# Gate and up products of the routed blocks, taken by halves of the input rows

### Which function is being tuned?

```python
def _L2_ffn_ref(x, Wg, W1, W2, W3, Ws1, Ws2, Ws3):
    E, K, H = 8, 2, 352
    xf = x.reshape(-1, c)                      # c = 256
    router = xf @ Wg
    top_logits, idx = jax.lax.top_k(router, K)
    probs = jax.nn.softmax(top_logits.astype(jnp.float32), axis=-1).astype(x.dtype)
    w = jnp.zeros((n, E), x.dtype).at[jnp.arange(n)[:, None], idx].add(probs)
    h = jax.nn.silu(jnp.einsum('tc,ech->eth', xf, W1)) * jnp.einsum('tc,ech->eth', xf, W2)
    y = jnp.einsum('eth,ehc,te->tc', h, W3, w)
    ...
```

### What was edited?

The two loops in `pe_block_in` change places. Both banks are waited for ahead of the first product; then for each half k of the input rows the gate product and the up product follow each other, with the same `x_inT` tile as stationary side. The semaphore counts for a full bank are given on the last half of each.

```diff
         def pe_block_in(pe, l, it, a, b, n, turned, e):
 
-            for j, name in enumerate((a, b)):
+            for name in (a, b):
                 for s in s2.vacated(l, it, name):
                     pe.wait_ge(*s)
                 fence(pe)
-                if j == 0:
-                    pe.wait_ge(*turned)
-                for k in range(KT):
+            pe.wait_ge(*turned)
+            for k in range(KT):
+                for j, name in enumerate((a, b)):
                     ins = nc.tensor.matmul(s2.tile(l, name)[:, 0:352], x_inT[:, n, k * P:(k + 1) * P],
                                            moe_ab[:, bass.ds(e, 1), k, 352 * j:352 * j + 352].rearrange("p a n -> p (a n)"),
                                            start=(k == 0), stop=(k == KT - 1))
-                ins.then_inc(s2.full.sem, 1)
+                    if k == KT - 1:
+                        ins.then_inc(s2.full.sem, 1)
```

### What did one profiled run look like?

How to read it: one execution, slowest core, us unless ns; L and a number is a source line. 1 busy time by engine, 2 the same in 40 slices (tenths; PEclk the granted TensorE clock), 3 DMA queues, 4 the chain that set the end, 5 groups by cost and what they waited for, 6 DMA issues and landing times.

```text
span 3044.6 us, 53651 instructions
## 1 busy us (share of the span) xinstructions
PE 2757.8 (91%) x15686; PEld 1797.1 (59%) x15687; DVE 1868.8 (61%) x4503; ACT 1385.4 (46%) x2011; POOL 401.0 (13%) x374
## 2 busy tenths in 40 slices
PE   5999999999989888888879999999999579999998
PEld 3566556655644444444437777776666457777766
DVE  6666666666647777777737777773122456666663
ACT  1644554455443555655645455532223144444443
POOL 2011001110100000000021211220111322222220
PEclk7999999999996999999999999999999789999999
DMA  7434553554412112222214111122311233333330
GB/s 216 152 126 132 174 164 103 165 174 143 120 49 70 60 57 71 71 70 62 65 52 169 47 36 55 48 90 72 109 62 58 85 99 103 110 107 109 103 98 16
DMA packets 158078, 294.55 MB, mean 97 GB/s; under 512 B 25056, under 2 KB 82784, under 8 KB 149184
## 3 DMA queue, kind: packets, MB, share of 16 engines
q1 hardware_dynamic: 145392, 259.59, 28.0%
q0 software_dynamic: 10464, 28.59, 3.0%
q10 hardware_dynamic: 2160, 5.61, 0.5%
HBM read 194.02 MB, written 99.68 MB: 96 GB/s over the span
## 4 chain that ended last, share of the span: by engine, by line
PE 68%; DVE 13%; issue 6%; DMA 6%; ACT 4%; POOL 2%; SPq 1%; DVEq 0%; ACTq 0%; POOLq 0%
PE bank_u L575 6%; PE pair L559 5%; PE pair L616 4%; PE pair L734 4%; PE pair L2173 3%; DVE nmax L912 3%; PE bank L2022 3%; PE pair L3113 3%; PE pair L778 3%; PE bank_m L3077 3%; PE bank L536 3%; PE bank L3077 3%; PE bank L2628 3%; PE pair L1520 2%; DMA k_a<-parts_dram 2%
## 5 line engine op out<-in xcount | busy, mean ns | idle before, releaser
L817 ACT ACTIVATE probs<-pair 128x1024 f32<-128x1024 f32 x512 | 502.0, 1021 | 204.8 <-PE pair L559 204.1
L912 DVE TENSOR_REDUCE nmax<-bank 128x1 f32<-128x512 f32 x664 | 442.2, 686 | 171.1 <-PE bank L536 121.9
L912 DVE TENSOR_REDUCE nmax<-bank_m 128x1 f32<-128x512 f32 x360 | 246.8, 686 | 112.7 <-PE bank_m L536 66.4
L575 PE MATMUL bank_u<-probs,vext 128*32 128x512 f32 x2048 | 283.6, 627 | 0.6 <-ACT uraw L804 0.5
L559 PE MATMUL pair<-q_a,k_a 98*128 98x512 f32 x512 | 173.8, 441 | 19.5 <-ACT probs L817 11.8
L536 PE MATMUL bank<-k_a,q_a 96*128 96x512 f32 x336 | 149.2, 479 | 29.5 <-DMA k_a<-parts_dram 26.3
L2321 DVE CUSTOM_DVE_ANT_0 bank<-bank,mask_q 128x128 f32<-128x128 f32 (+1 forms) x320 | 119.1, 421 | 91.5 <-PE bank_m L2062 74.4
L559 PEld LDWEIGHTS pair<-q_a,k_a 98*128 98x128 f32 x512 | 87.0, 196 | 115.5 <-ACT probs L817 77.1
L798 ACT ACTIVATE mrow<-bank 8x512 f32<-8x512 f32 x87 | 50.0, 575 | 230.5 <-PE bank L545 230.5
L3149 DVE TENSOR_TENSOR mid<-bank,gate 128x352 f32<-128x352 f32 x73 | 38.3, 525 | 161.9 <-PE bank L3077 161.9
L1493 PE MATMUL bank<-k,q 62*128 62x512 f32 x302 | 113.6, 480 | 26.5 <-DVE nmax L912 26.5
(11 more groups left out here) (470 smaller groups left out, 6033.7 us busy)
## 6 DMA issues: line engine op xcount, KB each, us to landing
parts_dram<-parts SPq DMA_DIRECT2D x64, 512.0 KB, 2.9
q<-parts_dram SPq DMA_DIRECT2D x126, 128.0 KB, 2.8
q_a<-parts_dram SPq DMA_DIRECT2D x31, 512.0 KB, 5.1
k_a<-parts_dram SPq DMA_DIRECT2D x31, 512.0 KB, 7.2
xs<-xres SPq DMA_DIRECT2D x24, 512.0 KB, 3.0
xl<-xs SPq DMA_DIRECT2D x24, 512.0 KB, 3.9
x_in<-xg SPq DMA_DIRECT2D x74, 128.0 KB, 2.1
yg_dram<-y_out POOLq DMA_DIRECT2D x72, 128.0 KB, 2.0
```

The lines of the kernel that those rows point to most:

```text
L575: ins = nc.tensor.matmul(bank_u[32 * h:32 * h + 32, :], vext[:, kt, kv(g, h), :], probs[:, kt % 2, h * SEQ:(h + 1) * SEQ], start=(kt == 0) ...
L817: nc.scalar.activation(probs[:, kt % 2, hp * 2 * SEQ:hp * 2 * SEQ + n], st.tile(l, name)[:, 0:n], ACT.Exp).then_inc(st.free["act"].sem, 1)
L912: nc.vector.tensor_reduce(nmax[:, g % 2, qt, h:h + 1], sc.tile(l, name)[:], AX, ALU.max, negate=True).then_inc(sc.free["dve"].sem, 1)
```

### How long did it take before?

| | |
|---|---|
| median of 3 runs | 3042.15 us (3040.12 to 3044.38) |
| the profiled execution's own time | 3046.33 us |
| its span | 3044.6 us |
| TensorE products (PE) | 2757.8 us, 91% |
| TensorE weight loads (PEld) | 1797.1 us, 59% |
| VectorE (DVE) | 1868.8 us, 61% |
| ScalarE (ACT) | 1385.4 us, 46% |
| mean granted TensorE clock | 0.961 |

### Faster or slower?

The kernel needs nearly the same time, 0.28% more.

The changed kernel takes 3053.52 us against 3044.08 us of the kernel before, medians of 18 runs each: ratio 1.0028, 95% interval [1.0018, 1.0037]. The ratio is taken from fast runs, and one execution of the changed kernel, at 5760.32 us, is not among them. By the ratio it is slower by 8.5 us, 5 to 11 us by the interval; the two medians lie 9.4 us apart. The profiled execution has a span of 3056.6 us.

The account below looks back on a forecast made before the run. The prediction took TensorE to bound the loop over 73 routed blocks, with weight loads hidden under the products. It added 2 us for the moved wait and marker: 3042.15 + 2 = 3044 us, 8 times in 10 between 3039 and 3050.

Parts of the forecast that it names:

- No gain from the shared stationary side: Gate and up products: neighbours with one stationary side still load twice, 190 ns each; a saved load, being hidden, saves no time.
- The later gate half costs nothing: Gate half full 0.59 us later; ScalarE's 463 ns just fit, the multiply starts nearly as before, even 0.1 us late costs nothing.
- The place of the loss: Ahead of the gate half in the 73 routed blocks: the up half's wait and marker, hidden before, make it 2 us slower.
- the two steps at 0.03 us a block: Up half's wait and marker moved ahead of the gate half, in each routed block: 73 x 0.03 = 2 us slower.
- 0.55 us as the step from transposes to gate product: In the routed loop before the change: time from a block's last transpose group to its gate product, 0.55 us.
- The strongest way to slower: Moved wait and marker cost 0.1 us of issue gap in each block, 7 us, 3049.5 us; chance of slower 0.2.

### Why was the prediction wrong?

The change was forecast as 2 us slower, 3044 us within 3039 to 3050; it came out 8.5 us slower by the ratio of 1.0028, at 3053.52 us. Of the forecast's miss of 9.5 us, 1.9 us come from its starting value: the kernel before measured 3044.08 us over 18 runs, 1.9 us above the 3042.15 us that the forecast was added to.

**The main cause, shown.** The loop takes two blocks of rows a turn, 36 turns in all. The wait for the up half's bank needs a register step of its own, and with its marker (an increment of a semaphore) it forms two steps on TensorE's queue. They moved from under the gate product's stream to a place ahead of it. In the first blocks, by the median of the 36 turns, they lengthen the time from the transposes of `mid` to the gate product from 486 to 729 ns, by 93 + 150 = 243 ns, which makes 36 x 0.243 = 8.7 us. The loop was measured 7.0 us longer. Moving the wait alone, with the products in their old order, made the loop 8.1 us longer; putting the wait back with the products in the new order brought the loop to 335.9 us, where the kernel before has 335.8; putting it back in the first blocks alone to 336.6 us; doubling it added 8.1 us more. The whole kernel's ratios go the same way but are coarser: moving the wait alone gave 1.0014 [1.0002, 1.0026], half of what 8.7 us would make.

**No gain from the shared stationary side: right.** The forecast held that two neighbouring passes with one stationary side would still load it twice, and that a saved load would save no time. The count of weight loads stayed 15687, each half's passes still have loads of their own of 190 ns, and in a second block the stream still starts a pass each 296 ns whatever the bank. No kernel here has fewer loads, so that a saved load would save nothing is read from that spacing and not tested.

**The later gate half costs nothing: right.** The forecast held that a gate half that is full 0.59 us later delays no reader of `mid`. With the new product order and the old place of the wait the kernel took 1.0004 [0.9991, 1.0017] of the time before, and the passes' wait for `mid` stayed at 1.8 us. The forecast's 5.7 us for that wait added 3.9 us seen in weight loads to 1.8 us seen in passes; only the 1.8 us are idle time of the passes.

**The place of the loss: right in kind.** That the wait and its marker would stand exposed ahead of the gate half, and that this makes the kernel slower, was forecast. That it does so almost only in the first block of a turn was not: the forecast charged all 73 blocks alike.

**Its size: the step that failed.** The forecast's sum has the two steps at 0.03 us a block, the author's estimate (73 x 0.03 = 2 us). No run shows that term; in its place the traces show 0.243 us in one block of two, 0.12 us a block on average, four times as much. Counted from start to start, a register step with a length of 32 ns held the queue for 93 ns, a satisfied wait with its marker, 51 ns long, for 150 ns, and the 243 ns by which the gate product came later are the sum of these two, not of the lengths. The starts were in the trace of the kernel before: its own register step ahead of the gate product starts at 2216.157, the step after it at 2216.250 us.

**A row that was not typical.** The forecast gave 0.55 us as the step from transposes to gate product, read off one block. That block was the second of its turn, right after TensorE had idled 4.07 us for loaded rows. The granted clock was 0.50 between 2208.4 and 2211.6 us, with 1.00 ahead of it and behind it; the down passes ahead took 2.92 us, where such a group takes 1.46, and the three transposes started 0.21 us apart instead of 0.11. So they filled the 0.55 us, and no gap stood there at all. Undisturbed second blocks are gapless at 0.33 us and first blocks have 0.49 us. Read over the whole loop, the trace of before shows two kinds of block, and by the medians the added steps cost 243 ns in the first blocks and nothing in the second, 329 ns before and 328 ns after.

**Why the first block.** A turn opens with three reads of an expert's number on TensorE's queue (PEldq in the rows), before (L3084) as after:

```profile
L3084 PEldq TENSOR_LOAD <-expert_of x109: 296/307/914, 2053.5 to 2384.3; - x109
L3084 PEldq SEQ_ASSERT  x109: 18/18/32, 2054.3 to 2385.0; - x109
```

With the register steps after each, three reads held the queue from 2204.325 to 2206.579 us in one turn of the changed kernel, while the last products of the turn before streamed. The wait for the transposes' bank followed at 2206.679 and the first transpose at 2206.785, 0.20 us after the down passes left room for it. In the kernel before, too, the opening of a turn cost 0.46 us: 0.21 ahead of the transposes, 0.16 ahead of the gate half and 0.10 between its first two passes, by the medians against those of second blocks. With the queue that late, each further step ahead of the gate half came on top in full. In second blocks the queue led the gate product by 0.69 us before and still by 0.39 us after, and nothing was lost. With one of the reads moved behind the first block's products, the time from transposes to gate product went to the gapless 329 ns with the moved wait still in place, and the kernel took 0.996 [0.9946, 0.9975] of the time before, where the changed one took 1.0028. With the products in their old order and the read moved, it took 0.995 [0.9933, 0.9967], so the changed order still gains nothing there. The strongest way to slower that the forecast named, 0.1 us in each block and 3049.5 us, was near in size (7 us) and wrong in its distribution.

**What stays open.** 8.7 us were worked out and 7.0 us measured in the loop. Summed from start to start over both traces, the step from transposes to gate product grew by 8.7 us in first blocks and by 0.5 us in second ones, all of that in three blocks that follow a wait of TensorE for `mid` or for rows: there, too, the queue had lost its lead. Some 1.6 us came back from down passes to transposes, nearly all in the few blocks around such waits, and some 0.5 us in the other steps. That a later queue finds its rows and `mid` done is argued from this and not tested. Each turn also opens with a branch on the same queue, 208 ns long, ahead of the reads, and no run took it away: moving a read is enough to give the lead back, but the reads need not be all that uses it up. The second block's wait alone being put back was not tried.

### What carries over to other kernels?

Ahead of moving a wait on the bounding engine's queue, find out where that queue leads its products: with a lead of 0.69 us two added steps were free here, and where the pass followed its address step at 0.10 us they cost their times to the next step's start, 93 and 150 ns. In a loop, take the first block of a turn apart from the others, as its queue may lead by less: here three reads into registers stood at the turn's opening, and moving one of them under the products was worth more (0.4 to 0.5%) than the whole change cost (0.28%). To share a stationary side, look first whether the weight loads are exposed and whether the count of loads would fall.

### What did the runs show of the hardware that had not been expected?

A wait that was already satisfied was not free on TensorE's queue. With the register step that forms its value and a semaphore increment it took 243 ns from start to start, and each one added ahead of a product that the queue did not lead made it later by about that: from 1993 to 2233 and to 2477 ns after the down pass. One read of a number from SBUF into a register of TensorE, with the steps that follow it, mostly held the queue for 0.65 to 0.85 us in the traces of before and after. Switching the PSUM bank after every second pass of a float32 product left the spacing of passes at 296 ns in the changed kernel and in the one with the wait put back.
